# Projecting the values of a windowed attention onto the partition quarters in which they are stored

**Profile.** How to read it: one execution, slowest core, us unless ns; L and a number is a source line. 1 busy time by engine, 2 the same in 40 slices (tenths; PEclk the granted TensorE clock), 3 DMA queues, 4 the chain that set the end, 5 groups by cost and what they waited for, 6 DMA issues and landing times.

```text
span 362.6 us, 10357 instructions
## 1 busy us (share of the span) xinstructions
PE 276.7 (76%) x3354; PEld 232.8 (64%) x3355; DVE 249.8 (69%) x477; ACT 247.9 (68%) x823; POOL 209.4 (58%) x286
## 2 busy tenths in 40 slices
PE   0868608859796969786755799999999999999200
PEld 0458404546554646464534799999999999999100
DVE  5996899878989898989791654555545554454074
ACT  5378423887989898987541578888888788878200
POOL 6789950687686858777361345445554554545333
PEclk9999955989999999999697999999999999999855
DMA  7489912411111101135003022222222222221297
GB/s 201 122 155 184 166 28 56 179 44 40 32 40 37 42 22 40 46 72 239 31 29 76 21 53 63 73 73 64 66 68 71 62 65 68 73 59 45 53 408 241
DMA packets 34885, 31.82 MB, mean 88 GB/s; under 512 B 4750, under 2 KB 31249, under 8 KB 34598
## 3 DMA queue, kind: packets, MB, share of 16 engines
q1 hardware_dynamic: 26310, 20.84, 23.9%
q0 software_dynamic: 4320, 8.47, 6.9%
q10 hardware_dynamic: 4224, 2.10, 1.9%
HBM read 16.03 MB, written 15.81 MB: 88 GB/s over the span
## 4 chain that ended last, share of the span: by engine, by line
PE 51%; ACT 12%; DVE 12%; issue 9%; POOL 8%; DMA 5%; SPq 1%; DVEq 0%; POOLq 0%; ACTq 0%
PE ps L1081 18%; PE ps L1090 17%; ACT vbd L468 4%; ACT pexp L498 4%; PE ps L928 3%; POOL x_sb L386 3%; DVE negm L738 3%; POOL slot_rows L402 2%; PE ps L1062 2%; DMA vbd<-expert_rows 2%; DVE st L613 2%; PE ps L956 2%; DVE pT L748 2%; ACT kz L460 2%; PE ps L905 2%
## 5 line engine op out<-in xcount | busy, mean ns | idle before, releaser
L429 POOL DMA_INDIRECT expert_rows<-y,xg x71 | 69.2, 975 | 67.1 <-ACT y L560 64.5
L552 ACT ACTIVATE hT<-ps,w_now 128x128 f32<-128x128 f32 x284 | 81.0, 368 | 18.4 <-PE ps L1081 17.8
L1081 PE MATMUL ps<-xgT,w_now 128*128 128x128 f32 x568 | 77.2, 280 | 2.1 <-issue 1.8
L498 ACT ACTIVATE pexp<-ps,negm 128x64 f32<-128x64 f32 x256 | 55.9, 332 | 32.0 <-DVE negm L738 31.6
L1090 PE MATMUL ps<-w_sb,hT 128*128 x568 | 75.2, 275 | 0.5 <-DVE y_sum_b L816 0.5
L402 POOL DMA_INDIRECT slot_rows<-zrow,slot x64 | 62.4, 975 | 17.6 <-issue 17.3
L1081 PEld LDWEIGHTS ps<-xgT,w_now 128*128 128x128 f32 x568 | 70.3, 195 | 3.1 <-issue 2.0
L1090 PEld LDWEIGHTS ps<-w_sb,hT 128*128 128x128 f32 x568 | 69.1, 192 | 0.8 <-issue 0.7
L816 DVE TENSOR_TENSOR y_sum_b<-ps,b_all 128x128 f32<-128x128 f32 x71 | 20.7, 291 | 57.9 <-PE ps L1090 57.8
L738 DVE TENSOR_REDUCE negm<-ps 128x16 f32<-128x1024 f32 x32 | 38.3, 1196 | 12.5 <-PE ps L928 12.4
L560 ACT ACTIVATE y<-y_sum_b,xg 128x128 f32<-128x128 f32 x71 | 28.5, 402 | 18.3 <-DVE y_sum_b L816 18.3
(11 more groups left out here) (161 smaller groups left out, 361.0 us busy)
## 6 DMA issues: line engine op xcount, KB each, us to landing
slot_rows<-zeros SPq DMA_DIRECT2D x9, 520.0 KB, 12.9
xg<-slot_rows SPq DMA_DIRECT2D x71, 65.0 KB
w_sb<-in_w SPq DMA_DIRECT2D x1, 2064.0 KB
w_sb<-in_w SPq DMA_DIRECT2D x1, 2048.0 KB, 9.2
pT<-expert_rows SPq DMA_DIRECT2D x4, 512.0 KB, 5.0
vbd<-expert_rows SPq DMA_DIRECT2D x4, 512.0 KB, 7.8
out<-x_sb ACTq DMA_DIRECT2D x8, 256.0 KB, 5.1
expert_rows<-y,xg POOLq DMA_INDIRECT x71
```

The lines of the kernel that those rows point to most:

```text
L429: gp.indirect_dma_start(y_dram, bass.IndirectOffsetOnAxis(ap=xg[:, n, D + 1:D + 2].bitcast(I32), axis=0), y[:, n % YRING, :], None, bounds ...
L498: ins = nc.scalar.activation(pexp[:, s, 64 * c:64 * c + 64], ps[:, 2 + 2 * s, 64 * c:64 * c + 64], ACT.Exp, bias=negm[:, s, c:c + 1])
L552: nc.scalar.activation(hT[:, r % 2, c], ps[:, r % 2, P * c:P * (c + 1)], ACT.Gelu, bias=w1_now[:, r % 2, DF + c:DF + c + 1]).then_inc(hT_s ...
L1081: ins = mm(ps[:, r % 2, P * c:P * (c + 1)], w1_now[:, r % 2, P * c:P * (c + 1)], xgT[:, r % 2, :], start=True, stop=True, skip_group_check ...
```

**Starting point.**

| what | value |
|---|---|
| time, median of 3 runs | 366.06 us |
| profiled execution: its time, its span | 364.29 us, 362.6 us |
| mean granted clock of TensorE | 0.925 of full speed |
| TensorE products, busy | 276.7 us (76%), 3354 instructions |
| VectorE, busy | 249.8 us (69%), 477 instructions |
| ScalarE, busy | 247.9 us (68%), 823 instructions |
| GpSimd, busy | 209.4 us (58%), 286 instructions |
| from 115 to 135 us of the span: TensorE, VectorE, ScalarE, GpSimd busy | 15.82, 18.54, 18.10, 13.76 us of 20; granted clock 1.00 |
| from 135 to 155 us of the span: the same | 17.03, 18.20, 18.25, 16.50 us of 20; granted clock 1.00 |

**Reference program.**

```python
V = (x @ Wv.T + bv).reshape(B, T, N_HEADS, D_HEAD).transpose(0, 2, 1, 3)     # x: layer norm of the input
scores = jnp.where((col <= row) & (row - col < 32), Q @ K.T / scale, -jnp.inf)
out = jnp.einsum('bhqk,bhkd->bhqd', softmax(scores), V)
```

**Modification.** The values are projected straight onto the partitions where the copies need them: the product for slot c takes 32 tokens as its weights and the 32 columns of the heads of slot c (one from each of the four groups) as its moving operand, and writes partitions 32c to 32c+31. There are 16 token blocks times 4 slots, 64 products a batch in four column groups in place of 4, and 4 products for the bias in place of 1. A copy into `vbd` then covers all 16 blocks of a slot: 4 copies of 32x512 a batch in place of 16 of 32x128. `V_AT` stays as it is and now counts slots: one copy after quad 1, one after quad 2, two after quad 3.

```diff
--- before.py
+++ after.py
@@ -216,13 +216,13 @@
             y_of_b = y_in[b].rearrange("p (t c d) -> p t c d", t=TB, c=2)
             return x_sb[:, b * TB:(b + 1) * TB, :], y_of_b[:, :, 0], y_of_b[:, :, 1]
 
-        def v_part(n, c):
-
-            return ps[QB * n:QB * (n + 1), 0, :].rearrange("p (t g h d) -> p t g h d", t=TB, g=G, h=4)[:, :, :, c, :]
-
-        def v_diag(u, n, c):
-
-            return vbd[QB * c:QB * (c + 1), u].rearrange("p (t n) g d -> p t n g d", n=4)[:, :, n, :, DH * c:DH * (c + 1)]
+        def v_part(c):
+
+            return ps[QB * c:QB * (c + 1), 0, :].rearrange("p (a d) -> p a d", d=DH)
+
+        def v_diag(u, c):
+
+            return vbd[QB * c:QB * (c + 1), u].rearrange("p n g d -> p (n g) d")[:, :, DH * c:DH * (c + 1)]
 
         def s_banks(j):
 
@@ -460,12 +460,11 @@
                     nc.scalar.activation(kz[:, u, h, QB:QB + S], ps[:, bank, :], ACT.Identity,
                                          bias=kbias[:, h:h + 1], scale=kmask[:, h:h + 1]).then_inc(k_sb, 1)
 
-            def values(b, u, quadrants):
-                if quadrants:
+            def values(b, u, slots_of_head):
+                if slots_of_head:
                     act.wait_ge(v_ps, b + 1)
-                for n in quadrants:
-                    for c in range(4):
-                        nc.scalar.activation(v_diag(u, n, c), v_part(n, c), ACT.Copy).then_inc(v_sb, 1)
+                for c in slots_of_head:
+                    nc.scalar.activation(v_diag(u, c), v_part(c), ACT.Copy).then_inc(v_sb, 1)
 
             def deviations(n, t0, t1):
                 act.wait_ge(var_ready, n + 1)
@@ -889,7 +888,7 @@
 
             def project_q(b, bank=0):
                 if bank == 0:
-                    pe.wait_ge(v_sb, 16 * b)
+                    pe.wait_ge(v_sb, 4 * b)
                 mm(ps[:, bank, :], wA[:, 0, :], xnT[:, bass.ds(b, 1), :].rearrange("p a s -> p (a s)"),
                    start=True, stop=True).then_inc(q_ps, 1)
 
@@ -899,11 +898,15 @@
 
             def project_v(b):
                 wait(pe, q_out, b + 1)
-                mm(ps[:, 0, :], ones_b[0:3, :], b3[:, O_BV:O_BV + D].unsqueeze(1).to_broadcast([3, TB, D]),
-                   start=True, stop=False, skip_group_check=True)
-                for j in range(TB):
-                    ins = mm(ps[:, 0, D * j:D * (j + 1)], xnT[:, bass.ds(b, 1), P * j:P * (j + 1)].rearrange("p a s -> p (a s)"),
-                             wA[:, 2, :], start=False, stop=(j == TB - 1), skip_group_check=True)
+                for c in range(4):
+                    bias = b3[:, O_BV:O_BV + D].rearrange("r (g c d) -> r g c d", g=G, c=4)[:, :, c, :]
+                    mm(ps[QB * c:QB * (c + 1), 0, :], ones_b[0:3, 0:QB], bias.unsqueeze(1).to_broadcast([3, NQ, G, DH]),
+                       start=True, stop=False, skip_group_check=True)
+                for m in range(NQ):
+                    for c in range(4):
+                        ins = mm(ps[QB * c:QB * (c + 1), 0, QB * m:QB * (m + 1)], xnT[:, b, QB * m:QB * (m + 1)],
+                                 wA[:, 2, :].rearrange("p (g c d) -> p g c d", g=G, c=4)[:, :, c, :],
+                                 start=False, stop=(m == NQ - 1), skip_group_check=True)
                 ins.then_inc(v_ps, 1)
 
             def scores(b, u, j):
@@ -992,7 +995,7 @@
 
                 for j in range(2):
                     scores(0, 0, j)
-                pe.wait_ge(v_sb, 16)
+                pe.wait_ge(v_sb, 4)
                 turn_xn(1)
                 turn_xn(2)
                 for b in range(1, B):
```

**Forecast.** The prediction took VectorE's work followed by one TensorE stretch to close each attention batch's cycle. From 366.1 us, it added 3.6 (six batches at 0.6) and took off 1.0 at the start: 368.7 us, range 364 to 374.

**Effect.** Change in run time: +1.9%.

The changed kernel takes 373.37 us (median of 4 runs, 372.52 to 374.59) where the kernel before takes 366.12 us; the ratio is 1.0191, with a 95% interval of 1.0151 to 1.0231. The profiled execution took 372.52 us and spans 370.8 us.

The account below looks back on a forecast made before the run.

Parts of the forecast that it names:

- The shorter copies count for little, about 0.15 us a batch: ScalarE's copies in attention: 1.7 us less work a batch, but at most about 0.15 us gained, as VectorE was busy without a gap.
- The stretch from the transposition to the scores of quad 2 closes the cycle, so a longer project_v is paid in full: TensorE's stretch after VectorE's transposition: 0.75 us more lies before quad 2's scores; less 0.15, a batch gets 0.6 us longer.
- 128 instructions at 11 to 18 ns, 1.9 us, so 0.75 us more a batch: project_v on TensorE: 1.16 us in 8 instructions becomes 128, estimated at 1.7 to 2.3 us and taken as 1.9 us.
- The four bias products overlap and cost as one: Bias of project_v on TensorE: four products in place of one should overlap, adding no time.
- The start gives back 1 us: Start of the kernel: batch 0's copies save 1.7 us, the first projection costs 0.75 more, so about 1 us is gained.
- The expert stage does not change: Expert stage: the change was expected to leave its time as it was.

**Why the prediction was right, and which of its terms were not.**

The outcome: 373.4 us against 366.1, slower by 1.9%. The forecast was 368.7 us, and its range of 364 to 374 holds the measured time by 0.6 us only; within 1%, which had the largest chance (0.52), did not come. The direction and the path were right, the size was met in part by luck: the products were put 3.5 us too dear over six batches (4.5 us against 1.0), and that stood in for most of the 4.6 us that came with pauses, for which there was no term.

The main cause is that the 64 short products of a batch, with their weight loads, are 256 instructions in a row, and TensorE uses them up faster than it gets them. In four of six steady batches it paused 0.5 to 1.3 us among them, in front of the scores that VectorE waits for. Halving the number of products with the same columns streamed (every second block of tokens left out) gave 367.7 us (ratio 1.002); keeping the number with a quarter of the columns (the other three quarters left out) kept the loss (373.0 us, 1.017); splitting the projection between two places gave 366.6 us (0.999). That the missing thing is instructions shows in the queue that carries them: it has 27 transfers of 16 KB against 19, and all 20 pauses in the steady batches of the five kernels that have them end 1.2 to 1.6 us after one of its transfers landed (in the changed kernel 1.28, 1.38, 1.28 and 1.39 us). In the two steady batches without a pause the block had landed 1.7 and 2.2 us before the first product. No row names the wait, and what fills the 1.2 to 1.6 us between the landing and the next instruction stays open.

- *The shorter copies count for little, about 0.15 us a batch.* Right, though the chain of the kernel before runs through the copies (17.6% of it from 115 to 160 us): VectorE's path was just as long within 0.2 us. The wide copies alone, with the old projection, gave 366.9 us (ratio 1.000), and the spacing of batches went from 17.23 to 17.1 us; the new projection with 16 copies a batch kept the loss (372.3 us). ScalarE lost 1.9 us of work a batch and waits longer for VectorE in front of the exponentials (19.1 us from 115 to 195 us, 11.7 before).
- *The stretch from the transposition to the scores of quad 2 closes the cycle, so a longer project_v is paid in full.* Right: VectorE's wait for those scores grew from 1.03 us to 2.62, 2.68, 2.34 and 2.92 us in the four batches with a pause. From the scores of quad 2 of one batch to those of the next (110.81, 129.25, 147.34, 166.02 us) the changed kernel took 1.21, 0.86 and 1.44 us longer than before, where the stretch took 1.37, 1.00 and 1.61 us longer: all was paid but about 0.15 us, the term of the copies.
- *128 instructions at 11 to 18 ns, 1.9 us, so 0.75 us more a batch.* This is the step that failed, in both its parts, and the sum came out too small. The rate was too dear: 128 take 1.30 us, 10 ns each, and the stretch with the bias grew by only 0.16 us where nothing interrupts it. What I left out was the pause: the rate came from runs of 24 and 40 instructions, in which the kernel before shows none. Over six batches the stretches grew by 5.6 us, of which 1.0 us is the products and 4.6 us comes with the pauses; I had put the growth at 4.5 us and the net of it at 3.6.

  The Trainium skill's page "Runtime: NRT & Kernel Launch" (Instruction fetch mechanics) says that instructions come in blocks of 16 KiB, 256 of them, and calls the cost of crossing from one block to the next "mostly hidden". The block size agrees with the queue (0.44 MB in 27 transfers); that the cost is hidden does not hold here, where up to 1.3 us shows in the steady batches of the changed kernel and 2.1 us with the projection placed last.
- *The four bias products overlap and cost as one.* Right: 0.40 us for four, 0.39 us for one.
- *The start gives back 1 us.* Wrong in sign in the profiled execution: the projection for batch 1 starts 1.3 us later (40.76 against 39.43 us). The parts of the bias landed later in this execution (the first project_v starts at 15.41 against 14.67 us), and from 18 to 24 us TensorE was granted half its clock, 1.2 GHz, where the kernel before had the full 2.4 GHz; so its own work, and no longer the copies, set the start. With the wide copies alone the second project_q started 0.9 us earlier than before, so the gain is there when TensorE does not take it back.
- *The expert stage does not change.* Right between its first and last row transposition (137.1 against 136.9 us). The stretch behind it was 1.6 us longer in the profiled execution, with a last load of 11.0 us against 7.2; nothing in the change touches it, and whether it belongs to the change was not tried.

Two batches also ran longer at a lower clock: from 82 to 86 us the granted clock was 0.54 against 0.88, and from 98 to 102 us 0.67 against 1.00. The first follows an idle stretch of 2.5 us of TensorE, which the kernel before has too (2.7 us). It is not what the verdict rests on: the kernel with half as many products took as long over that batch (21.3 us from one project_v to the next, 20.2 before the change) without the loss, and the one with a quarter of the columns took 20.2 us, with the loss. In the profiled executions, 8.2 us apart, these two batches are some 2.2 us longer than before beyond what their stretches explain; with the later start and the pauses the changed kernel is 8.7 us behind at the last steady scores and 6.4 us when the expert stage begins. What the last batch gives back, and how much of the 1.7 us between 5.6 and the 7.3 us of the medians is the clock, the start or the tail, stays open.

**What to carry to other kernels.**

Count instructions, not only columns, when a product is cut into column tiles: 64 small products cost hardly more engine time than 4 large ones here (1.30 us against 1.16), but 256 instructions in 1.3 us met pauses of up to 1.3 us in the steady batches. In the changed kernel 2.3 to 2.6 us passed from the start of a block's transfer until TensorE went on behind a pause, and the burst uses about 200 instructions a microsecond (256 in 1.30 us). Spread such a burst between places where the engine waits anyway; moving it whole only moves the pause. And before making copies cheaper, look at what the next wait ends on: here ScalarE, 90% busy beside VectorE at 93%, was relieved of 1.9 us a batch, and the batch became 0.14 us shorter.

**What the runs showed of the hardware.**

- Column-tiled float32 products of 32 weight columns follow each other every 10 ns an instruction over 128 instructions, with 8 moving columns (1.26 us) as with 32 (1.30 us). The Trainium skill's page "TensorEngine Tiling (Array Packing)" (Instruction Overhead) says that a product of one moving column takes as long as one of 60; between 8 and 32 columns these runs agree. With 64 columns it is 17 ns an instruction (1.10 us for 64).
- The pause in a run of short instructions stands after a fixed instruction in the steady batches: 77, 82, 88 and 93 products into project_v in successive batches, the same for 8 and for 32 moving columns and with 4 or 16 copies. It is 0.5 to 1.4 us there, and 0.85 to 2.1 us where more short products follow.
- TensorE goes on 1.2 to 1.6 us after a 16 KB block of instructions has landed, in 20 pauses of five kernels. In the kernel before, which asks for two blocks in each steady batch of 17.2 us (at 118.77, 125.31, 136.38 and 143.15 us, for instance), no pause follows from them.
- In the first projection of the changed kernel, at 41 us, the second of two pauses ends so (2.40 us long, 1.45 us after a landing); the first, of 0.48 us, follows no landing, and its cause stays open.
